# Softmax denominators of the second message layer: summed once for all edge tiles in front of the loop instead of tile by tile

## The chip, the cores and the metric

One core of one Trainium2 chip runs the whole program. The metric is the device time of one execution in microseconds (us). The kernel before has three timed runs and one execution that was recorded by the hardware profiler.

## The reference

The reference applies four residual blocks to a table x of 10000 nodes by 512 features, `x = x + layer(relu(layernorm(x)))`; each layer gathers and scatters over the same 5000 edges, sorted by destination. The part that is changed is the second layer, a graph attention with 8 heads of 64 features, cut here to its sums:

```
e = exp(e - e_max[dst])
e_sum = zeros((n, 8)).at[dst].add(e)
alpha = e / (e_sum[dst] + 1e-10)
msg = h_src * alpha[:, :, None]
out = zeros((n, 8, 64)).at[dst].add(msg).reshape(n, 512)
```

Since the denominator depends on the destination alone, the kernel sums `e * h_src` and `e` separately over the edges of a destination and divides at the end.

## The kernel before, in words

The program runs its stages one after another, each closed by a barrier over all engines (`Core.run`, L99 to L104). The stage concerned is `layer1_sums` (L1543). The 5000 edges lie in ET = 40 tiles of 128 rows (partitions), numbered 0 to 39 here; tiles come in EG = 10 groups of GROUP = 4, and `j` is a tile's place in its group and the number of its buffer.

The front of the stage works on the logits of all edges at once: they are turned on TensorE, running maxima are scanned on VectorE, ScalarE takes the exponential, the probabilities are turned back and copied to `logit` (L1662), and ScalarE and VectorE split them into a rounded part `Ph` (L1603) and a rest `Pl` (L1666). Every product on TensorE is made of such a rounded part and a rest, in two matmuls.

The loop then does for each tile:

- GpSimd (POOL in the profile) multiplies the messages by the probabilities, `Y` (L1619). It waits until the split of the tile that used this buffer four tiles earlier is done (`y_lo`, L1617).
- ScalarE copies Y to the rounded `Yh` (L1609).
- VectorE (DVE in the profile) makes the rest `Yl = Y - Yh`, the **split** (L1670).
- TensorE (PE in the profile) sums the tile's rows by destination: `match` of the tile is the fixed operand, 4 matmuls of 256 columns give the 512 features in two PSUM banks of `s` (L1741, L1742), and 2 matmuls of 8 columns give the denominators in columns 256 to 263 of the second bank (L1744, L1745). It counts `sum_ready` up on the last of these. Then 6 more matmuls add the same for the tiles' first destinations into the accumulator `c` (L1748 to L1752). Before a tile it waits for `y_lo` and for the result two tiles back to have left `s` (`scaled`, L1736).
- VectorE adds 1e-10 to the 8 denominators, `den` (L1673), takes the reciprocal, `inv` (L1675), and multiplies, `T` (L1677), which the sync engine stores to HBM (L1589).

VectorE's order is written out in `group` (L1688): the split runs two tiles ahead, so it is split of tile k+2, then den, inv and T of tile k, then split of tile k+3, and so on; the splits of tiles 0 and 1 stand in front of the loop (L1696, L1697). After the last tile the accumulator `c` is closed (L1754) and normed in the same way (L1703).

Of the kernel before, what the change touches and what calls it, by code (L numbers as in the profile page):

```python
# [10 lines left out]
ALU = mybir.AluOpType  # L11
ACT = mybir.ActivationFunctionType

P = 128
# [9 lines left out]
HEADS = 8  # L24
HD = F // HEADS
GW = F // 2
HALF = IN // 2
GROUP = 4
NEW = P - 1
ET = 40  # L30
EG = ET // GROUP
# [26 lines left out]
def over(ap, shape):  # L58
    return ap.broadcast_to(shape)
# [31 lines left out]
class Core:  # L91
# [14 lines left out]
    def sem(self, name):  # L106
        self.sems.append(self.nc.alloc_semaphore(name))
        return self.sems[-1]

    def sb(self, stack, name, shape, dt=F32):  # L110
        return stack.enter_context(self.nc.sbuf_tensor(name, shape, dt))
# [1431 lines left out]
def layer1_sums(nc, core, a, keep, msg, logit, match, T1):  # L1543

    sem = core.sem
# [2 lines left out]
    cols_ready, cols_out, topped, shifted, exped, back_ready = (sem("s_" + n) for n in ("cols", "colsout", "top", "shift", "exp", "back"))  # L1548
    prob_ready, p_hi, p_lo = sem("s_prob"), sem("s_phi"), sem("s_plo")
    init, weighed, y_hi, y_lo, sum_ready, row_ready = (sem("e_" + n) for n in ("init", "weighed", "yhi", "ylo", "sum", "row"))  # L1550
    den_step, scaled, go = (sem("e_" + n) for n in ("denstep", "scaled", "go"))
    stored = [sem(f"e_st{b}") for b in range(GROUP)]
    LW = (GW, GW + HEADS)
    RS = 2
    CH = EG * HEADS
    CW = GROUP * P
    with ExitStack() as st:
# [11 lines left out]
        Yh, Yl = sb("Yh", [P, GROUP, F], F32R), sb("Yl", [P, GROUP, F], F32R)  # L1569
        zeros = sb("zeros", [P, GW + HEADS])  # L1570
        heads = sb("heads", [P, ET, ET], F32R)
        den, inv = sb("den", [P, HEADS]), sb("inv", [P, HEADS])
        T = sb("T", [P, GROUP, F])
        turn = core.ps(st, "e_turn_ps", [P, 512])
        back = core.ps(st, "e_back_ps", [P, 512])
        s = core.ps(st, "e_s_ps", [P, 2 * RS, 512])
        c = core.ps(st, "e_c_ps", [P, 2, 512])
        half = HEADS // 2
        flat_prob = logit[:, :, :, :].rearrange("p j h g -> p (j h g)")

        with nc.Block() as block:
# [43 lines left out]
            def _(dve):  # L1625
# [43 lines left out]
                    dve.wait_ge(y_hi, g * GROUP + (j + 1))  # L1669
                    dve.tensor_tensor(Yl[:, j, :], Y[:, j, 0, :], Yh[:, j, :].bitcast(F32), ALU.subtract).then_inc(y_lo, 1)  # L1670

                def normed(out, acc, n, rows):
                    dve.tensor_scalar(den[0:rows, :], acc[0:rows, 1, GW:GW + HEADS], 1e-10, None, ALU.add).then_inc(den_step, 1)  # L1673
                    dve.wait_ge(den_step, n * 2 + 1)
                    dve.reciprocal(inv[0:rows, :], den[0:rows, :]).then_inc(den_step, 1)  # L1675
                    dve.wait_ge(den_step, n * 2 + 2)
                    dve.tensor_tensor(out.rearrange("p (a h d) -> p a h d", a=2, d=HD),  # L1677
                                      acc[0:rows, :, 0:GW].rearrange("p a (h d) -> p a h d", d=HD),
                                      over(inv[0:rows, :].rearrange("p (a h) -> p a h", a=2).unsqueeze(3), [rows, 2, half, HD]),
                                      ALU.mult).then_inc(scaled, 1)  # L1680

                def sums(g, j):
                    t = g * GROUP + j
                    dve.wait_ge(sum_ready, t + 1)
                    dve.wait_ge(stored[j], g * 16)
                    normed(T[:, j, :], s[:, 2 * (j % RS):2 * (j % RS) + 2, :], t, P)

                def group(g, last):  # L1688
                    for j in range(GROUP):
# [5 lines left out]

                split(0, 0)  # L1696
                split(0, 1)  # L1697
                with dve.Fori(0, EG - 1) as g:
                    group(g, False)
                group(EG - 1, True)  # L1700
                dve.wait_ge(row_ready, ET + GROUP + 1)
                dve.wait_ge(stored[0], 16 * EG)
                normed(T[0:ET, 0, :], c[0:ET, :, :], ET, ET)  # L1703

            @block.tensor
            def _(pe):
                for j in range(GROUP):
                    mm = pe.transpose(turn[0:CH, j * P:(j + 1) * P], flat_prob[:, j * CH:(j + 1) * CH], keep["ident"][:, :])
                mm.then_inc(turned, 1)
                pe.wait_ge(local, 2)  # L1710
                pe.wait_ge(linked, 2)
                for k, col in enumerate((top[:, CW - 1:CW], left[:, CW - 1:CW], top[:, 0:1], right[:, 0:1])):
                    mm = pe.matmul(turn[0:1, k * CH:(k + 1) * CH], col, keep["ident"][0:CH, 0:CH], start=True, stop=True)
                mm.then_inc(rows_ready, 1)
                pe.wait_ge(init, 2)
                pe.wait_ge(chained, 2)
                for k, row in enumerate((before[:, 0:CH], after[:, 1:CH + 1])):
                    mm = pe.matmul(back[0:CH, 320 + 2 * k:322 + 2 * k], row, keep["ident"][0:1, 0:2], start=True, stop=True)
                mm.then_inc(cols_ready, 1)
                pe.wait_ge(exped, 1)  # L1720
                for j in range(GROUP):
                    mm = pe.transpose(back[:, j * CH:(j + 1) * CH], L[:, j * P:(j + 1) * P], keep["ident"][0:CH, 0:CH])
                mm.then_inc(back_ready, 1)

                pe.sem_inc(y_lo, GROUP)
                pe.sem_inc(row_ready, GROUP)
                pe.sem_inc(scaled, RS)
                pe.wait_ge(init, 4)
                for h in range(2):
                    pe.matmul(c[0:ET, h, 0:LW[h]], zeros[:, 0:ET], zeros[:, 0:LW[h]], start=True, stop=False)  # L1730
                pe.wait_ge(p_lo, 1)
                for g in range(EG):
                    for j in range(GROUP):
                        t = g * GROUP + j
                        pe.wait_ge(y_lo, t + (1 + GROUP))
                        pe.wait_ge(scaled, t + 1)  # L1736
                        own = match[:, t, :]
                        head = heads[:, t, :]
                        for h in range(2):
                            w = slice(GW * h, GW * h + GW)  # L1740
                            pe.matmul(s[:, 2 * (j % RS) + h, 0:GW], own, Yh[:, j, w], start=True, stop=False)  # L1741
                            pe.matmul(s[:, 2 * (j % RS) + h, 0:GW], own, Yl[:, j, w], start=False, stop=True)  # L1742
                        share = s[:, 2 * (j % RS) + 1, GW:GW + HEADS]
                        pe.matmul(share, own, Ph[:, j, :, g], start=True, stop=False)  # L1744
                        pe.matmul(share, own, Pl[:, j, :, g], start=False, stop=True).then_inc(sum_ready, 1)  # L1745
                        for h in range(2):
                            w = slice(GW * h, GW * h + GW)
                            pe.matmul(c[0:ET, h, 0:GW], head, Yh[:, j, w], start=False, stop=False)  # L1748
                            pe.matmul(c[0:ET, h, 0:GW], head, Yl[:, j, w], start=False, stop=False)
                        share = c[0:ET, 1, GW:GW + HEADS]  # L1750
                        pe.matmul(share, head, Ph[:, j, :, g], start=False, stop=False)
                        pe.matmul(share, head, Pl[:, j, :, g], start=False, stop=False).then_inc(row_ready, 1)  # L1752
                for h in range(2):
                    mm = pe.matmul(c[0:ET, h, 0:LW[h]], zeros[:, 0:ET], zeros[:, 0:LW[h]], start=False, stop=True)  # L1754
                mm.then_inc(row_ready, 1)
# [1046 lines left out]
```

## Time and profile before

| | |
|---|---|
| median of 3 runs | 2776.52 us (2774.21 to 2776.92) |
| profiled execution, its own time | 2777.23 us |
| its span | 2775.5 us |
| busy: PE / PEld / DVE | 2393.4 / 2047.9 / 1568.3 us |
| busy: ACT / POOL | 1078.7 / 825.5 us |
| the loop of `layer1_sums` in the span | 1827.4 us (first product on POOL) to 1908.2 us (last product on DVE) |

PE is TensorE's matmuls, PEld its loads of the fixed operand, which run beside them. A busy share is an average over eight stages with different limits; this change touches one stage of some 100 us, so what it is worth has to be read from that stretch of the trace. The clock granted to TensorE changes between two levels, 1.2 GHz (0.50 in the trace) and 2.4 GHz (1.00).

### The profile page before, as it was taken

The numbers are of one execution on the slowest core, as the hardware profiler recorded it, in microseconds if no ns is written. First come the engines' busy times: TensorE is split into PE (matmuls) and PEld (weight loads), VectorE is DVE, ScalarE is ACT, GpSimd is POOL, SyncE is SP. The second block draws the span as 40 slices with busy tenths as digits, with TensorE's granted clock in tenths as the row PEclk, the third lists the DMA queues.
The fourth block names the chain that finished last, engine by engine and source line by source line (L and its number), as shares of the span: only waits on it lengthen the run. The fifth ranks groups of instructions, "written<-read, shape, count | busy, mean of one in ns | idle before, by whom it ended". The sixth has DMA issues, their size and how long they took to land. (4 is left out here: it accounts for less than half of the span.)

```text
span 2775.5 us, 39392 instructions
## 1 busy us (share of the span) xinstructions
PE 2393.4 (86%) x13443; PEld 2047.9 (74%) x13443; DVE 1568.3 (57%) x3060; ACT 1078.7 (39%) x1858; POOL 825.5 (30%) x684
## 2 busy tenths in 40 slices
PE   7889999999999899999999799955777348999465
PEld 7878888989989789999999688854232237777364
DVE  6733232332323566666666633385999657787554
ACT  2234333333433334333333356633665443333332
POOL 1001010101000211111111144345997345665566
PEclk9999999999999899999999889978888689999788
DMA  6101010101002333323333234324565584766444
GB/s 213 47 9 58 19 57 19 57 19 47 19 15 82 103 112 113 106 105 121 125 133 112 79 110 121 91 79 168 190 218 189 174 278 168 263 250 228 145 153 133
DMA packets 118895, 327.93 MB, mean 118 GB/s; under 512 B 25965, under 2 KB 39405, under 8 KB 100763
## 3 DMA queue, kind: packets, MB, share of 16 engines
q1 hardware_dynamic: 75186, 229.79, 23.0%
q0 software_dynamic: 42336, 97.19, 11.9%
q8 instruction: 39, 0.64, 0.1%
q14 instruction: 38, 0.30, 0.0%
q10 hardware_dynamic: 1296, 0.01, 0.0%
HBM read 245.35 MB, written 128.49 MB: 135 GB/s over the span
## 5 line engine op out<-in xcount | busy, mean ns | idle before, releaser
L137 PE MATMUL b_y_ps<-W23h,b_Rh 128*128 128x320 f32 x800 | 249.2, 311 | 0.0
L138 PE MATMUL b_y_ps<-W23l,b_Rh 128*128 128x320 f32 x800 | 246.0, 308 | 0.0
L139 PE MATMUL b_y_ps<-W23h,b_Rl 128*128 128x320 f32 x800 | 246.0, 308 | 0.0
L1055 POOL DMA_INDIRECT c_G<-T,c_idx x80 | 83.5, 1043 | 452.1 <-DVE c_U L1152 429.8
L137 PE MATMUL b_hid_ps<-b_hTh,W1h 128*128 128x512 f32 x500 | 201.1, 402 | 7.9 <-ACT b_Rh L668 7.9
L137 PE MATMUL c_u_ps<-W1h,c_hTh 128*128 128x320 f32 x640 | 201.2, 314 | 1.0 <-DVE c_U L1152 1.0
L139 PE MATMUL b_hid_ps<-b_hTh,W1l 128*128 128x512 f32 x500 | 199.9, 400 | 0.0
L138 PE MATMUL b_hid_ps<-b_hTl,W1h 128*128 128x512 f32 x500 | 199.9, 400 | 0.0
L138 PE MATMUL c_u_ps<-W1l,c_hTh 128*128 128x320 f32 x640 | 197.7, 309 | 0.0
L139 PE MATMUL c_u_ps<-W1h,c_hTl 128*128 128x320 f32 x640 | 197.7, 309 | 0.0
L766 DVE TENSOR_TENSOR b_Rl<-b_R,b_Rh 128x512 fp32r<-128x512 f32 x100 | 69.2, 692 | 226.9 <-ACT b_Rh L668 226.9
L608 POOL DMA_INDIRECT b_X<-in_x,b_idx x32 | 32.3, 1009 | 490.9 <-PE b_tp_ps L869 482.4
L1966 PE MATMUL n_z_ps<-n_G,n_D 128*128 128x512 f32 x160 | 98.9, 705 | 76.0 <-ACT n_D L1846 32.4
L137 PE MATMUL c_o_ps<-W1h,c_zh 128*128 128x512 f32 x400 | 163.2, 408 | 0.0
L138 PE MATMUL c_o_ps<-W1l,c_zh 128*128 128x512 f32 x400 | 158.0, 395 | 0.0
L139 PE MATMUL c_o_ps<-W1h,c_zl 128*128 128x512 f32 x400 | 157.8, 395 | 0.0
L1092 ACT ACTIVATE c_R<-c_tp_ps,c_b 128x512 f32<-128x512 f32 x100 | 69.0, 690 | 224.7 <-PE c_tp_ps L1235 224.7
L791 DVE TENSOR_TENSOR b_Yl<-b_y_ps,b_Yh 128x320 fp32r<-128x320 f32 x80 | 39.3, 491 | 202.8 <-ACT b_Yh L680 202.8
L138 PEld LDWEIGHTS b_y_ps<-W23l,b_Rh 128*128 128x128 f32 x800 | 150.1, 188 | 0.5
L137 PEld LDWEIGHTS b_y_ps<-W23h,b_Rh 128*128 128x128 f32 x800 | 150.0, 188 | 0.5
L139 PEld LDWEIGHTS b_y_ps<-W23h,b_Rl 128*128 128x128 f32 x800 | 149.9, 187 | 0.0
L667 ACT ACTIVATE b_R<-b_hid_ps,b 128x512 f32<-128x512 f32 x100 | 68.9, 689 | 184.1 <-PE b_hid_ps L139 173.5
(417 smaller groups left out, 6941.4 us busy)
## 6 DMA issues: line engine op xcount, KB each, us to landing
b_X<-in_x SPq DMA_DIRECT2D x21, 1024.0 KB, 5.2
x<-n_O SPq DMA_DIRECT2D x20, 1032.0 KB, 4.9
g_X<-x SPq DMA_DIRECT2D x20, 1032.0 KB, 6.9
x<-c_XB SPq DMA_DIRECT2D x20, 1028.0 KB, 4.5
n_X<-x SPq DMA_DIRECT2D x20, 1028.0 KB, 7.3
x<-g_O SPq DMA_DIRECT2D x20, 1024.0 KB, 3.8
c_XB<-in_x SPq DMA_DIRECT2D x19, 1024.0 KB, 5.4
out<-g_B SPq DMA_DIRECT2D x19, 1024.0 KB, 4.8
```

The lines of the kernel that those rows point to most:

```text
L137: pe.matmul(out, ah, bh, start=first, stop=False)
L138: pe.matmul(out, ah, bl, start=False, stop=False)
L139: return pe.matmul(out, al, bh, start=False, stop=last)
L608: pool.indirect_dma_start(X[:, i // GROUP, i % GROUP, :], None, a["x"][:, :], bass.IndirectOffsetOnAxis(idx[:, i:i + 1], 0), bounds_check= ...
L667: act.activation(R[:, :], hid[:, m % 2, :], ACT.Relu, bias=l0["b1"][:, m:m + 1]).then_inc(relu_ready, 1)
L766: dve.tensor_tensor(Rl[:, m, :], R[:, :], Rh[:, m, :].bitcast(F32), ALU.subtract).then_inc(hid_lo, 1)
L791: dve.tensor_tensor(Yl[:, t % 2, w], y[:, h, 0:HALF], Yh[:, t % 2, w].bitcast(F32), ALU.subtract).then_inc(y_out[h], 1)
L1055: pool.indirect_dma_start(G[:, i // GROUP, i % GROUP, :], None, T0[:, :], bass.IndirectOffsetOnAxis(idx[:, i:i + 1], 0), bounds_check=ROWS ...
L1092: act.activation(R[:, k % 2, :], tp[:, k % 2, :], ACT.Relu, bias=b3[:, c:c + 1]).then_inc(z_hi, 1)
L1966: pe.matmul(z[:, i, :], D[:, g % 2, j, :], G[:, g % RG, j, :], start=True, stop=False)
```

## The change

All 80 matmuls of 8 columns that sum the tiles' denominators stand in front of the tiles on TensorE and write 40 times 8 = 320 columns of the PSUM tile `turn`, which the front of the stage has done with. On VectorE one addition and one reciprocal over 128x320 replace the 40 pairs of 128x8; they stand after the two splits in front of the loop and wait for the new semaphore `shares_ready`. In the loop T reads its 8 columns of the wide `inv`. The closing tile of `c` keeps its own pair, with buffers of its own.

```diff
--- before.py
+++ after.py
@@ -1548,6 +1548,7 @@
     cols_ready, cols_out, topped, shifted, exped, back_ready = (sem("s_" + n) for n in ("cols", "colsout", "top", "shift", "exp", "back"))
     prob_ready, p_hi, p_lo = sem("s_prob"), sem("s_phi"), sem("s_plo")
     init, weighed, y_hi, y_lo, sum_ready, row_ready = (sem("e_" + n) for n in ("init", "weighed", "yhi", "ylo", "sum", "row"))
+    shares_ready = sem("e_shares")
     den_step, scaled, go = (sem("e_" + n) for n in ("denstep", "scaled", "go"))
     stored = [sem(f"e_st{b}") for b in range(GROUP)]
     LW = (GW, GW + HEADS)
@@ -1569,13 +1570,15 @@
         Yh, Yl = sb("Yh", [P, GROUP, F], F32R), sb("Yl", [P, GROUP, F], F32R)
         zeros = sb("zeros", [P, GW + HEADS])
         heads = sb("heads", [P, ET, ET], F32R)
-        den, inv = sb("den", [P, HEADS]), sb("inv", [P, HEADS])
+        den, inv = sb("den", [P, ET, HEADS]), sb("inv", [P, ET, HEADS])
+        den_last, inv_last = sb("denlast", [ET, HEADS]), sb("invlast", [ET, HEADS])
         T = sb("T", [P, GROUP, F])
         turn = core.ps(st, "e_turn_ps", [P, 512])
         back = core.ps(st, "e_back_ps", [P, 512])
         s = core.ps(st, "e_s_ps", [P, 2 * RS, 512])
         c = core.ps(st, "e_c_ps", [P, 2, 512])
         half = HEADS // 2
+        shares = turn[:, 0:ET * HEADS].rearrange("p (t h) -> p t h", h=HEADS)
         flat_prob = logit[:, :, :, :].rearrange("p j h g -> p (j h g)")
 
         with nc.Block() as block:
@@ -1669,21 +1672,17 @@
                     dve.wait_ge(y_hi, g * GROUP + (j + 1))
                     dve.tensor_tensor(Yl[:, j, :], Y[:, j, 0, :], Yh[:, j, :].bitcast(F32), ALU.subtract).then_inc(y_lo, 1)
 
-                def normed(out, acc, n, rows):
-                    dve.tensor_scalar(den[0:rows, :], acc[0:rows, 1, GW:GW + HEADS], 1e-10, None, ALU.add).then_inc(den_step, 1)
-                    dve.wait_ge(den_step, n * 2 + 1)
-                    dve.reciprocal(inv[0:rows, :], den[0:rows, :]).then_inc(den_step, 1)
-                    dve.wait_ge(den_step, n * 2 + 2)
+                def normed(out, acc, inverse, rows):
                     dve.tensor_tensor(out.rearrange("p (a h d) -> p a h d", a=2, d=HD),
                                       acc[0:rows, :, 0:GW].rearrange("p a (h d) -> p a h d", d=HD),
-                                      over(inv[0:rows, :].rearrange("p (a h) -> p a h", a=2).unsqueeze(3), [rows, 2, half, HD]),
+                                      over(inverse.rearrange("p o (a h) -> p (o a) h", a=2).unsqueeze(3), [rows, 2, half, HD]),
                                       ALU.mult).then_inc(scaled, 1)
 
                 def sums(g, j):
                     t = g * GROUP + j
                     dve.wait_ge(sum_ready, t + 1)
                     dve.wait_ge(stored[j], g * 16)
-                    normed(T[:, j, :], s[:, 2 * (j % RS):2 * (j % RS) + 2, :], t, P)
+                    normed(T[:, j, :], s[:, 2 * (j % RS):2 * (j % RS) + 2, :], inv[:, bass.ds(t, 1), :], P)
 
                 def group(g, last):
                     for j in range(GROUP):
@@ -1695,12 +1694,21 @@
 
                 split(0, 0)
                 split(0, 1)
+                dve.wait_ge(shares_ready, 1)
+                dve.tensor_scalar(den[:, :, :], shares, 1e-10, None, ALU.add).then_inc(den_step, 1)
+                dve.wait_ge(den_step, 1)
+                dve.reciprocal(inv[:, :, :], den[:, :, :]).then_inc(den_step, 1)
+                dve.wait_ge(den_step, 2)
                 with dve.Fori(0, EG - 1) as g:
                     group(g, False)
                 group(EG - 1, True)
                 dve.wait_ge(row_ready, ET + GROUP + 1)
                 dve.wait_ge(stored[0], 16 * EG)
-                normed(T[0:ET, 0, :], c[0:ET, :, :], ET, ET)
+                dve.tensor_scalar(den_last[:, :], c[0:ET, 1, GW:GW + HEADS], 1e-10, None, ALU.add).then_inc(den_step, 1)
+                dve.wait_ge(den_step, 3)
+                dve.reciprocal(inv_last[:, :], den_last[:, :]).then_inc(den_step, 1)
+                dve.wait_ge(den_step, 4)
+                normed(T[0:ET, 0, :], c[0:ET, :, :], inv_last[:, :].unsqueeze(1), ET)
 
             @block.tensor
             def _(pe):
@@ -1732,6 +1740,12 @@
                 for g in range(EG):
                     for j in range(GROUP):
                         t = g * GROUP + j
+                        pe.matmul(shares[:, t, :], match[:, t, :], Ph[:, j, :, g], start=True, stop=False)
+                        mm = pe.matmul(shares[:, t, :], match[:, t, :], Pl[:, j, :, g], start=False, stop=True)
+                mm.then_inc(shares_ready, 1)
+                for g in range(EG):
+                    for j in range(GROUP):
+                        t = g * GROUP + j
                         pe.wait_ge(y_lo, t + (1 + GROUP))
                         pe.wait_ge(scaled, t + 1)
                         own = match[:, t, :]
@@ -1739,10 +1753,8 @@
                         for h in range(2):
                             w = slice(GW * h, GW * h + GW)
                             pe.matmul(s[:, 2 * (j % RS) + h, 0:GW], own, Yh[:, j, w], start=True, stop=False)
-                            pe.matmul(s[:, 2 * (j % RS) + h, 0:GW], own, Yl[:, j, w], start=False, stop=True)
-                        share = s[:, 2 * (j % RS) + 1, GW:GW + HEADS]
-                        pe.matmul(share, own, Ph[:, j, :, g], start=True, stop=False)
-                        pe.matmul(share, own, Pl[:, j, :, g], start=False, stop=True).then_inc(sum_ready, 1)
+                            mm = pe.matmul(s[:, 2 * (j % RS) + h, 0:GW], own, Yl[:, j, w], start=False, stop=True)
+                        mm.then_inc(sum_ready, 1)
                         for h in range(2):
                             w = slice(GW * h, GW * h + GW)
                             pe.matmul(c[0:ET, h, 0:GW], head, Yh[:, j, w], start=False, stop=False)
```

On TensorE, where the tiles' loop begins, the program before has this order (`e_c_ps` is `c`, `e_s_ps` is `s`, the products on `e_zeros` open the accumulator):

```order
L1730 MATMUL e_c_ps<-e_zeros 40x264
L1741 MATMUL e_s_ps<-e_Yh,match 128x256
L1742 MATMUL e_s_ps<-e_Yl,match 128x256
L1741 MATMUL e_s_ps<-e_Yh,match 128x256
L1742 MATMUL e_s_ps<-e_Yl,match 128x256
L1744 MATMUL e_s_ps<-e_Ph,match 128x8
L1745 MATMUL e_s_ps<-e_Pl,match 128x8
L1748 MATMUL e_c_ps<-e_Yh,e_heads 40x256
```

With the change the same place reads as follows (`e_turn_ps` is `turn`; the second and third row here are the last of 40 such pairs):

```order
L1738 MATMUL e_c_ps<-e_zeros 40x264
...
L1743 MATMUL e_turn_ps<-e_Ph,match 128x8
L1744 MATMUL e_turn_ps<-e_Pl,match 128x8
L1755 MATMUL e_s_ps<-e_Yh,match 128x256
L1756 MATMUL e_s_ps<-e_Yl,match 128x256
L1755 MATMUL e_s_ps<-e_Yh,match 128x256
L1756 MATMUL e_s_ps<-e_Yl,match 128x256
L1760 MATMUL e_c_ps<-e_Yh,e_heads 40x256
```

All 80 products on `Ph` and `Pl` now precede the first product on `Yh`; a tile has 10 matmuls where it had 12.

On VectorE the entry of the loop reads before (two splits, then the loop's first tile):

```order
L1670 TENSOR_TENSOR e_Yl<-e_Y,e_Yh 128x512 x2
L1698 UNCONDITIONAL_BRANCH
L1698 ISA
L1670 TENSOR_TENSOR e_Yl<-e_Y,e_Yh 128x512
L1684 REGISTER_ALU
L1685 REGISTER_ALU
L1673 TENSOR_SCALAR e_den<-e_s_ps 128x8
L1674 ISA
L1675 RECIPROCAL e_inv<-e_den 128x8
L1676 REGISTER_ALU
L1677 TENSOR_TENSOR e_T<-e_s_ps,e_inv 128x512
```

and with the change:

```order
L1673 TENSOR_TENSOR e_Yl<-e_Y,e_Yh 128x512 x2
L1698 TENSOR_SCALAR e_den<-e_turn_ps 128x320
L1700 RECIPROCAL e_inv<-e_den 128x320
L1702 UNCONDITIONAL_BRANCH
L1702 ISA
L1673 TENSOR_TENSOR e_Yl<-e_Y,e_Yh 128x512
L1683 REGISTER_ALU
L1684 REGISTER_ALU
L1676 ISA
L1676 TENSOR_TENSOR e_T<-e_s_ps,e_inv 128x512
```

The wide pair stands between the second and the third split, so the third split waits behind it; inside the loop T follows the split directly.

## Rows read from the trace of the kernel before

**Rows 1.** Timeline just behind the stage, GpSimd: start us, us, engine, line, operation, names.
```profile
1911.25 5.29 POOL L1827 MEMSET n_G<- 128x2048 f32 x3 [13.19 <-POOLq L104]
```

**Rows 2.** Groups of instructions, 1829 to 1907 us, TensorE: busy, mean ns, idle before.
```profile
L1741 PE MATMUL e_s_ps<-e_Yh,match 128*128 128x256 f32 x80 | 24.8, 331 | 20.3 <-DVE e_T L1677 17.8 <-issue 2.5
```

**Rows 3.** Waits, 1840 to 1897 us: in total, times, longest.
```profile
POOL e_Y L1619 <- DVE e_Yl L1670: 24.9, 30, 0.8
```

**Rows 4.** Timeline in the middle of the loop, VectorE and GpSimd.
```profile
1857.34 1.06 POOL L1619 TENSOR_TENSOR e_Y<-msg,logit 128x512 f32 x1 [0.83 <-DVE e_Yl L1670]
1858.01 0.94 DVE L1670 TENSOR_TENSOR e_Yl<-e_Y,e_Yh 128x512 fp32r<-128x512 f32 x1
1859.23 1.06 POOL L1619 TENSOR_TENSOR e_Y<-msg,logit 128x512 f32 x1 [0.83 <-DVE e_Yl L1670]
1859.30 0.69 DVE L1677 TENSOR_TENSOR e_T<-e_s_ps,e_inv 128x512 f32<-128x512 f32 x1
1859.90 0.94 DVE L1670 TENSOR_TENSOR e_Yl<-e_Y,e_Yh 128x512 fp32r<-128x512 f32 x1
...
1860.77 0.15 DVE L1673 TENSOR_SCALAR e_den<-e_s_ps 128x8 f32<-128x8 f32 x1
...
1861.19 0.69 DVE L1677 TENSOR_TENSOR e_T<-e_s_ps,e_inv 128x512 f32<-128x512 f32 x1
```

**Rows 5.** Timeline of the loop's first tiles, VectorE and GpSimd.
```profile
1831.16 1.51 POOL L1619 TENSOR_TENSOR e_Y<-msg,logit 128x512 f32 x1
1831.88 1.33 DVE L1670 TENSOR_TENSOR e_Yl<-e_Y,e_Yh 128x512 fp32r<-128x512 f32 x1
...
1836.57 1.06 POOL L1619 TENSOR_TENSOR e_Y<-msg,logit 128x512 f32 x1
...
1836.65 1.53 DVE L1670 TENSOR_TENSOR e_Yl<-e_Y,e_Yh 128x512 fp32r<-128x512 f32 x1
```

**Rows 6.** Timeline, loads for the 8-column matmuls: tile 0, then a middle tile.
```profile
1831.16 0.33 PEld L1744 LDWEIGHTS e_s_ps<-e_Ph,match 128*128 128x128 f32 x1
1831.37 0.33 PEld L1745 LDWEIGHTS e_s_ps<-e_Pl,match 128*128 128x128 f32 x1
...
1862.46 0.19 PEld L1744 LDWEIGHTS e_s_ps<-e_Ph,match 128*128 128x128 f32 x1
1862.58 0.19 PEld L1745 LDWEIGHTS e_s_ps<-e_Pl,match 128*128 128x128 f32 x1
```

**Rows 7.** An earlier run of 8-column matmuls (L1480): ns min/median/max, first and last start.
```profile
L1480 PEld LDWEIGHTS d_proj_ps<-d_diag,d_X x64: 286/333/333, 1599.4 to 1612.8; 128*128 128x128 f32 x64
L1480 PE MATMUL d_proj_ps<-d_diag,d_X x64: 361/361/380, 1599.4 to 1612.9; 128*128 128x8 f32 x64
```

**Rows 8.** Busy time by stretch: PE, PEld, DVE, ACT, POOL, then the granted clock.
```profile
1599.00:1613.00 14.00, 13.59 (x64) 13.59 (x65) 2.29 (x1) 6.55 (x8) 0.03 (x1) 0.50 0.11 34
1834.90:1840.00 5.10, 3.38 (x33) 3.25 (x31) 4.96 (x10) 1.86 (x3) 3.79 (x4) 1.00 0.28 103
```

**Rows 9.** Single lines on VectorE: ns min/median/max, first and last start.
```profile
L1675 DVE RECIPROCAL e_inv<-e_den x41: 195/203/206, 1833.3 to 1907.3; 128x8 f32<-128x8 f32 x40, 40x8 f32<-40x8 f32 x1
...
L390 DVE RECIPROCAL dis<-a_root x1: 646/646/646, 138.6 to 138.6; 128x80 f32<-128x80 f32 x1
...
L1662 DVE COPY logit<-e_back_ps x1: 492/492/492, 1826.0 to 1826.0; 128x320 f32<-128x320 f32 x1
```

**Rows 10.** Timeline, VectorE in front of the loop.
```profile
1827.47 1.34 DVE L1666 TENSOR_TENSOR e_Pl<-logit,e_Ph 128x320 fp32r<-128x320 f32 x1 [0.53 <-ACT e_Ph L1603]
```

**Rows 11.** Timeline of the last tiles, where GpSimd has no more work.
```profile
1897.67 0.94 DVE L1670 TENSOR_TENSOR e_Yl<-e_Y,e_Yh 128x512 fp32r<-128x512 f32 x1
...
1899.57 0.68 DVE L1670 TENSOR_TENSOR e_Yl<-e_Y,e_Yh 128x512 fp32r<-128x512 f32 x1
...
1904.68 0.19 PEld L1741 LDWEIGHTS e_s_ps<-e_Yh,match 128*128 128x128 f32 x1 [0.34 <-issue]
...
1907.54 0.68 DVE L1677 TENSOR_TENSOR e_T<-e_c_ps,e_inv 40x512 f32<-40x512 f32 x1
```

## The prediction

> **What bounds the kernel now.** I first asked whether this stage is on the path at all. It is closed by a barrier, and behind it GpSimd had stood idle for 13.19 us before its first work of the next stage [rows 1]: whatever the stage's end moves, the program's end moves by as much, unless the next stage is waiting for something else, and I see nothing of that kind. So only this stage has to be worked out, against the profiled execution's 2777.23 us (0.7 us above the median of 2776.52).
>
> Next, the loop. TensorE is idle 20.3 us in front of its tiles and waits there for T, VectorE's last operation on a tile [rows 2], so TensorE is not the bound. VectorE looks like it: in the timeline it is never idle: den starts at 1860.77, T at 1861.19, so den and inv take 0.42 us of each tile's 1.89 us (T to T, 1859.30 to 1861.19) [rows 4]. Read that way, the change takes 0.42 us from every tile.
>
> But look at how long the split takes. It lasts 0.94 us in the middle of the loop [rows 4] and 0.68 us at the end, when GpSimd has finished [rows 11]. And look at where it ends: the product on GpSimd that starts at 1859.23 ends at 1860.29, and the split that starts at 1859.90 ends at 1860.84, 0.55 us after it [rows 4]. In the first tiles the split that starts at 1836.65 lasts 1.53 us and ends at 1838.18; the product beside it ended at 1837.63, again 0.55 us earlier [rows 5]. The one at 1831.88 ends at 1833.21, 0.54 us after a product that ended at 1832.67 [rows 5]. The split's start doesn't matter, then; it stands until the product is over and needs 0.55 us from there. T, in contrast, takes 0.69 us beside a product [rows 4], and about that (0.68 us, with 40 rows) without one [rows 11].
>
> The product in turn waits for the split: 30 times, 24.9 us [rows 3]; GpSimd is four tiles ahead, all its buffers are full, and it starts 0.28 us after each split's end (1858.95 to 1859.23) [rows 4]. So the loop is a closed ring of two engines: 0.28 us to start the product, 1.06 us for the product, 0.55 us for the split behind it, together 1.89 us, which is exactly the interval of the products (1857.34 to 1859.23) [rows 4]. Den, inv and T lie beside the product.
>
> The Trainium skill says so as a rule ("SBUF — State Buffer", Who interferes with whom): a VectorE instruction with two SBUF inputs and a GpSimd instruction that reads SBUF exclude each other for a whole instruction, and one that has at most one SBUF input is free of it. By that rule the loop keeps 1.89 us and the sum is the one below; if the split ran at its own speed beside the product, the loop would shorten as in the second rival. The trace agrees with the rule by the 0.55 us in all three places.
>
> **The change part by part.** Tiles are numbered from 0; "split 2" is the split of tile 2.
>
> *The loop.* Without den and inv, T follows the split at once and the next split is issued 0.61 us after T was (1859.30 to 1859.90) [rows 4], about 0.53 us after the last split's end, where it was 0.95 us. The product still starts at 0.28 us, so it is still first, and the split still ends 1.89 us after the one before. Removing 40 den and 40 inv is worth **nothing** in the loop; the split merely stands longer, about 1.36 us instead of 0.94. What hides the 0.42 us is the product's 1.06 us; if it went away, they would count in full. The 2 matmuls per tile that leave TensorE lie in its idle time too. At half clock, where loads are 0.21 us apart [rows 6], its 10 loads of a tile take at most 2.1 us, which over the two or three tiles that it may last is half a microsecond; the range has room for it.
>
> *The sums in front.* 80 matmuls of 8 columns, each with its own load of 128x128. The price depends on the clock. At half clock two such loads are 0.21 us apart (1831.16, 1831.37), at full clock 0.12 (1862.46, 1862.58) [rows 6]. There is an almost equal run of work in this program: 64 such pairs, first load at 1599.4, last at 1612.8, which is 13.4 / 63 = 0.213 us each [rows 7], and the granted clock was 0.50 over all of it, although TensorE was busy 13.59 of 14.00 us [rows 8]. I take that one, since it is the same work for as long. TensorE may start when Pl is done, 1827.47 + 1.34 = 1828.81 [rows 10], say 1828.9. The last load starts 79 x 0.213 = 16.8 us later, at 1845.7; its matmul starts 0.1 us later and lasts 0.36 us [rows 7]: shares are ready at **1846.2**. Nothing hides this: VectorE has done splits 0 and 1 by 1831.8 and waits. While it waits, GpSimd fills its four buffers, so the ring starts in its locked form at once.
>
> *The wide pair.* Den over 128x320 out of PSUM: a copy of that shape took 0.49 us [rows 9]. For inv no row has 320 columns: 8 take 0.203 us and 80 take 0.646 us [rows 9], 6.15 ns for each further column, so 320 take 0.646 + 240 x 0.00615 = 2.12 us. Bounds: no less than the 0.65 us of 80 columns, no more than four times that, 2.6 us. Both and their gaps end at 1848.95. Split 2 then runs without a product beside it, 0.68 us [rows 11], and ends at **1849.7**. TensorE's first tiles are ready by then.
>
> *Against before.* Split 4 ended at 1838.18 [rows 5], and split 36 at 1897.67 + 0.94 = 1898.61 [rows 11]. Now split 36 ends 34 intervals after split 2: 1849.7 + 34 x 1.89 = 1914.0. That is **+15.4 us**.
>
> *The last tiles.* With GpSimd done, VectorE runs unblocked and here the removed pairs count. After split 36 it issues T, split, T, split, T, split, T, 0.61 us apart from 0.07 us before that split's end; the last of these, T of tile 37, ends at 4.27 us, and TensorE's tile 39 starts 0.12 us later, at 4.4 where it was 1904.68 - 1898.61 = 6.07 [rows 11]. From there to the end of the last product on VectorE (1908.22) it was 3.54 us [rows 11], less 0.23 us for the two matmuls that are gone. 7.7 us instead of 9.6: **-1.9 us**.
>
> *Sum:* +15.4 - 1.9 = +13.5 us, 2790.7 against the profiled execution and **2790.0** against the median. A measurement of this kernel can tell about 0.2%, 5.6 us, from no change.
>
> **The rivals.**
>
> *The clock comes up during the sums.* In the run before TensorE had full clock from 1834.9 on [rows 8], behind wide matmuls. If it comes up there too, 28 loads run at 0.213 us and 52 at 0.115 us: 6.0 + 6.0 = 12.0 us instead of 17, so the time is 2785.0. All 80 at full clock would take 9.2 us, 2782.3. For it: the engine is as busy. Against it: rows 8. The Trainium skill's rule for loads ("TensorE: Matmul & The Clock Gate", LDWEIGHTS) is the column count over 1.2, in ns: 107 ns, 8.5 us for the 80 and about 2781.6 as an estimate; the trace has that speed only at full clock and twice it at half. Chance 0.13.
>
> *VectorE is the bound after all.* Then each interval loses 0.42 us, 1.47 us is left and 34 x 0.42 = 14.3 us come back: 2775.7, no change. For it: VectorE's gapless timeline, and that in the first tiles, with GpSimd not yet four tiles ahead, a split came straight behind another (1831.88) [rows 5]. Against it: the split's ends in rows 4 and 5, and the full buffers at the loop's entry. Chance 0.07.
>
> *Faster.* Relieved of den and inv, VectorE stays clear of GpSimd's products, and the split takes 0.68 us in all tiles as it does in the last ones [rows 11]. The loop then runs at T plus split, 0.61 + 0.61 = 1.22 us, and 34 x 0.67 = 22.8 us come back: 2767.2. It decides from an interval of 1.33 us down, since (13.5 + 5.6) / 34 = 0.56 us must come off each. Against it: the product with its start alone is 0.28 + 1.06 = 1.34 us. Chance 0.04.
>
> *T blocks the product.* T now starts before the product, not after it. If it held the product up until its end, 0.62 us after the split's, each interval would grow by 0.34 us, and 34 of them to 2801.6. Against it: T isn't slowed beside a product, which speaks for no shared resource. Chance 0.04.
>
> **How the numbers follow.** My forecast keeps 0.72. The range 2782 to 2793 takes in the forecast and the clock rival, 0.85 together: its lower end is all loads at full clock, its upper end the reciprocal's upper bound and some 2.5 us for handovers and for the next stage meeting another phase of the clock. Faster 0.04 (third rival), same 0.07 (second), slower 0.89 (the rest).
>
> **What would show it.** 80 loads on TensorE between 1829 and 1846 with a granted clock of 0.50; one reciprocal of about 2.1 us; products on GpSimd still 1.89 us apart; splits of 1.36 us, ending 0.55 us after a product. The forecast is wrong if the products come less than 1.8 us apart in the loop, or if the loads come 0.12 us apart.

## The result, and the profile after

The changed kernel takes 2790.45 us (median of 6 runs, 2783.64 to 2794.27) against 2775.36 us for the kernel before in the same comparison (6 runs, 2772.15 to 2776.92). The ratio is 1.0056, with a 95% interval from 1.0044 to 1.0067: slower by 12 to 19 us. The forecast was 2790.0 us and slower. The profiled execution takes 2790.89 us, 13.7 us more than that of before.

From the page of the changed kernel, the span and section 1. VectorE's, ScalarE's and GpSimd's busy times have hardly moved from those in the table of before. TensorE's matmuls and its loads show 8.9 and 11.3 us more; a load for an 8-column matmul takes 0.33 us in front of the loop (below), where it took 0.19 us in a middle tile of before [rows 6]. None of these busy times tells what lies on the path, and so where 13.6 us of span come from:

```profile
span 2789.1 us, 39278 instructions
PE 2402.3 (86%) x13443; PEld 2059.2 (74%) x13443; DVE 1569.5 (56%) x2982; ACT 1078.7 (39%) x1858; POOL 825.5 (30%) x684
```

The loads of the sums in front (L1743 and L1744; ns min/median/max, first and last start), and then the busy time of a stretch in it (PE, PEld, DVE, ACT, POOL, granted clock):

```profile
L1743 PEld LDWEIGHTS e_turn_ps<-e_Ph,match x40: 288/333/333, 1828.3 to 1844.9; 128*128 128x128 f32 x40
L1744 PEld LDWEIGHTS e_turn_ps<-e_Pl,match x40: 333/333/333, 1828.4 to 1845.1; 128*128 128x128 f32 x40
```
```profile
1829.00:1845.00 16.00, 16.00 (x77) 16.00 (x76) 2.00 (x2) 1.85 (x3) 5.08 (x5) 0.50 0.00 1
```

80 loads from 1828.3 to 1845.1 are 16.8 / 79 = 0.213 us each, with the clock at 0.50 throughout, as in the row that the forecast went by [rows 7, 8]. VectorE is busy 2.00 of these 16 us: it waits.

VectorE and GpSimd at the entry of the loop, timeline of the changed kernel (start us, us, engine, line, operation, names, idle before and what ended it):

```profile
1845.53 0.49 DVE L1698 TENSOR_SCALAR e_den<-e_turn_ps 128x320 f32<-128x320 f32 x1 [14.39 <-PE e_turn_ps L1744]
1846.05 2.15 DVE L1700 RECIPROCAL e_inv<-e_den 128x320 f32<-128x320 f32 x1
1848.43 0.69 DVE L1673 TENSOR_TENSOR e_Yl<-e_Y,e_Yh 128x512 fp32r<-128x512 f32 x1 [0.23 <-DVE e_inv L1700]
1849.04 0.68 DVE L1676 TENSOR_TENSOR e_T<-e_s_ps,e_inv 128x512 f32<-128x512 f32 x1
1849.64 1.37 DVE L1673 TENSOR_TENSOR e_Yl<-e_Y,e_Yh 128x512 fp32r<-128x512 f32 x1
1850.94 0.68 DVE L1676 TENSOR_TENSOR e_T<-e_s_ps,e_inv 128x512 f32<-128x512 f32 x1
1851.54 1.37 DVE L1673 TENSOR_TENSOR e_Yl<-e_Y,e_Yh 128x512 fp32r<-128x512 f32 x1
```
```profile
1849.41 1.06 POOL L1622 TENSOR_TENSOR e_Y<-msg,logit 128x512 f32 x1 [15.33 <-DVE e_Yl L1673]
1851.30 1.06 POOL L1622 TENSOR_TENSOR e_Y<-msg,logit 128x512 f32 x1 [0.83 <-DVE e_Yl L1673]
```

These are the counterparts of [rows 4]. The split is issued at 1849.64, earlier behind the last one than before, and stands 1.37 us where it stood 0.94. It ends at 1851.01, 0.54 us after the product beside it (1849.41 + 1.06 = 1850.47). The products still come 1.89 us apart, and GpSimd's idle time before each is the 0.83 us that it was. VectorE has been relieved of two operations per tile and shows it only as a longer third one. T now starts before the product, 1850.94 against 1851.30, and the product still takes 1.06 us: T does not hold it up.

The last tiles, against [rows 11]: split 36 and the last product on VectorE.

```profile
1912.01 1.37 DVE L1673 TENSOR_TENSOR e_Yl<-e_Y,e_Yh 128x512 fp32r<-128x512 f32 x1
...
1920.40 0.68 DVE L1676 TENSOR_TENSOR e_T<-e_c_ps,e_invlast 40x512 f32<-40x512 f32 x1
```

From the end of split 36 (1913.38) to the end of the last product (1921.08) it is 7.7 us, where it was 9.6.

### The profile page after: what moved, and what is told of

It reads as the page before. It is cut to its first block and busy times, and to the rows that moved or that the text cites. A ratio compares the mean times of both kernels' runs of the same rounds, so it can differ in the third digit from the quotient of the medians.

```text
span 2789.1 us, 39278 instructions
## 1 busy us (share of the span) xinstructions
PE 2402.3 (86%) x13443; PEld 2059.2 (74%) x13443; DVE 1569.5 (56%) x2982; ACT 1078.7 (39%) x1858; POOL 825.5 (30%) x684
```

## The experiments

Two questions stood behind the forecast. Is it the exclusion between GpSimd's product and VectorE's split that holds the loop at 1.89 us? And is the front of sums paid in full? Seven kernels went at them. For all of them the table gives two times: the median of the runs with the difference to the kernel before of the same comparison, and, from the profiled execution alone, the time from GpSimd's first product to the end of VectorE's last one, which leaves the rest of the program out, and the interval of the splits (from the end of split 4 to that of split 36, divided by 32).

| kernel | median us | to before, us | first product to last, us | interval, us |
|---|---|---|---|---|
| before | 2775.36 | | 80.8 | 1.89 |
| changed | 2790.45 | +15.1 | 94.3 | 1.89 |
| pair gone | 2760.66 | -13.1 | 63.9 | 1.47 |
| GpSimd held back | 2774.25 | +0.5 | 80.4 | 1.47 |
| split reads PSUM | 2764.67 | -9.1 | 70.7 | 1.20 |
| den three times | 2774.96 | +1.2 | 81.5 | 1.89 |
| den on ScalarE | 2760.06 | -15.4 | 65.9 | 1.47 |
| rounded sums only | 2779.22 | +3.7 | 85.7 | 1.89 |
| wide sums | 2785.78 | +10.3 | 89.7 | 1.89 |

The kernel before measured 2773.72 us (20 runs) beside pair gone, GpSimd held back, split reads PSUM and den three times, and 2775.50 us (15 runs) beside the last three. The medians scatter by some us against the stretch; the stage alone starts between 1824.4 and 1828.9 us in these profiles. What is said below of a few us rests on the stretch.

**Pair gone** (the kernel before without den and inv; the division is left out).

```diff
+                dve.memset(inv[:, :], 1.0).then_inc(den_step, 1)
...
                 def normed(out, acc, n, rows):
-                    dve.tensor_scalar(den[0:rows, :], acc[0:rows, 1, GW:GW + HEADS], 1e-10, None, ALU.add).then_inc(den_step, 1)
-                    dve.wait_ge(den_step, n * 2 + 1)
-                    dve.reciprocal(inv[0:rows, :], den[0:rows, :]).then_inc(den_step, 1)
-                    dve.wait_ge(den_step, n * 2 + 2)
...
+                dve.wait_ge(den_step, 1)
                 split(0, 0)
```

> The kernel before with den and inv taken out of the loop and nothing put in front: T multiplies by ones (the division by the denominators is left out; the sums on TensorE stay). Theory (products on GpSimd and splits on VectorE exclude each other, and the ring is locked at 1.89 us only while GpSimd is four tiles ahead): the split is now issued 0.53 us after the one before it ended, inside the 0.92 us that a product queued behind that split still needs, so the two take turns at 0.92 + 0.55 = 1.47 us, GpSimd never gets four ahead, and the time is about 2775.4 - 35 x 0.42 = 2761. If TensorE's slow first tiles let GpSimd slip ahead, the loop locks at 1.89 us and the time is 2773. Rival (the locked ring is the only form): 1.89 us, 2773. Rival (VectorE's own work bounds the loop): 1.47 us, 2761.

Measured: 2760.66 us, ratio 0.9944 (0.9925 to 0.9963). Its groups from 1825 to 1925 us (busy, mean ns, idle before) and its timeline on both engines:

```profile
L1619 POOL TENSOR_TENSOR e_Y<-msg,logit 128x512 f32 x40 | 58.1, 1489 | 39.9 <-DVE logit L1665 39.9
```
```profile
1860.11 0.94 DVE L1671 TENSOR_TENSOR e_Yl<-e_Y,e_Yh 128x512 fp32r<-128x512 f32 x1
1860.98 0.68 DVE L1674 TENSOR_TENSOR e_T<-e_s_ps,e_inv 128x512 f32<-128x512 f32 x1
1861.58 0.95 DVE L1671 TENSOR_TENSOR e_Yl<-e_Y,e_Yh 128x512 fp32r<-128x512 f32 x1
...
1859.01 5.90 POOL L1619 TENSOR_TENSOR e_Y<-msg,logit 128x512 f32 x4
```

GpSimd's products now read 1.49 us each without a pause, VectorE's splits come 1.47 us apart: the two engines hand the shared resource to each other at once, and each instruction's duration includes its wait for the other. So the ring has a second form, and 1.89 us isn't the price of the exclusion alone. This refutes the rival that the locked form is the only one. It doesn't separate the theory from "VectorE's own work bounds the loop", which gives the same 1.47 us.

**GpSimd held back** (the changed kernel with one wait more).

```diff
+                weigh(0)
+                pool.wait_ge(den_step, 2)
-                with pool.Fori(0, EG) as g:
+                with pool.Fori(0, EG - 1) as g:
+                    weigh(g + 1)
```

Here `weigh(g)` is the old body of GpSimd's loop, the four products of group g.

> The changed kernel with one wait more: GpSimd makes the four products of group 0 and then waits for the wide reciprocal before it goes on, so that it isn't two further products ahead when the loop starts. No work is added or removed. Theory: products and splits take turns, 1.47 us a tile over the 34 tiles, splits of 1.33 to 1.37 us and products of 1.50 us in the trace, 2790.4 - 34 x 0.42 = 2776. Rival (the locked ring is the only form): 1.89 us a tile and 2790 or more. Rival (VectorE's own work bounds the loop): VectorE's work is the same, so nothing changes, 2790.

Measured: 2774.25 us (10 runs, 2767.29 to 2777.31), ratio 0.9995 (0.9985 to 1.0005) against before. By the medians it is 16 us under the changed kernel, by the stretch 13.9 us (94.3 to 80.4). Its timeline, and GpSimd's products behind the added wait:

```profile
1849.63 0.69 DVE L1679 TENSOR_TENSOR e_Yl<-e_Y,e_Yh 128x512 fp32r<-128x512 f32 x1 [0.23 <-DVE e_inv L1706]
1850.24 0.68 DVE L1682 TENSOR_TENSOR e_T<-e_s_ps,e_inv 128x512 f32<-128x512 f32 x1
1850.84 0.94 DVE L1679 TENSOR_TENSOR e_Yl<-e_Y,e_Yh 128x512 fp32r<-128x512 f32 x1
1851.71 0.68 DVE L1682 TENSOR_TENSOR e_T<-e_s_ps,e_inv 128x512 f32<-128x512 f32 x1
1852.31 0.94 DVE L1679 TENSOR_TENSOR e_Yl<-e_Y,e_Yh 128x512 fp32r<-128x512 f32 x1
...
1849.87 5.77 POOL L1623 TENSOR_TENSOR e_Y<-msg,logit 128x512 f32 x4 [16.61 <-DVE e_inv L1706]
```
```profile
L1623 POOL TENSOR_TENSOR e_Y<-msg,logit 128x512 f32 x36 | 52.7, 1500 | 16.6 <-DVE e_inv L1706 16.6
```

This is the run that decides. Not an instruction of work is different from the changed kernel; a wait was added; and 14 us are gone. With the same work on VectorE the interval is 1.47 us here and 1.89 us there, so VectorE's work doesn't set it. What sets it is how far GpSimd is ahead when the loop starts. Queued one product behind the split, it takes its turn; with all four buffers full it waits for the split to end, starts 0.28 us later, and always comes in before VectorE's next split.

**Split reads PSUM** (the changed kernel; the rests of the products are left out of the sums).

```diff
+                dve.memset(back[:, :], 0.0)
...
-                    dve.tensor_tensor(Yl[:, j, :], Y[:, j, 0, :], Yh[:, j, :].bitcast(F32), ALU.subtract).then_inc(y_lo, 1)
+                    dve.tensor_tensor(Yl[:, j, :], back[:, :], Yh[:, j, :].bitcast(F32), ALU.subtract).then_inc(y_lo, 1)
```

> The changed kernel with the split's first input read from a PSUM bank of zeros and old values instead of from Y (the rests of the products are left out of the sums); same shape, same waits, one SBUF input instead of two, and one memset of the bank at the stage's start. Theory (exclusion by the second SBUF input): the split no longer stands for the product, 0.7 us instead of 1.37, the loop runs at T plus split, about 1.25 us, up to 1.35 if GpSimd's product with its start bounds it: 2790.4 - 34 x 0.54 to 0.64 = 2769 to 2772. Rival (the product's end releases the split through some wait in the program): splits of 1.37 us, 1.89 us a tile, 2790.

Measured: 2764.67 us, ratio 0.9966 (0.9951 to 0.998). Its groups and its timeline:

```profile
L1622 POOL TENSOR_TENSOR e_Y<-msg,logit 128x512 f32 x40 | 42.5, 1068 | 60.6 <-DVE logit L1668 39.9 <-DVE e_Yl L1674 16.2
L1674 DVE TENSOR_TENSOR e_Yl<-e_back_ps,e_Yh 128x512 fp32r<-128x512 f32 x40 | 27.2, 679 | 1.1 <-ACT e_Yh L1612 0.9 <-DVE e_inv L1701 0.2
```
```profile
1859.46 0.68 DVE L1677 TENSOR_TENSOR e_T<-e_s_ps,e_inv 128x512 f32<-128x512 f32 x1
1860.06 0.68 DVE L1674 TENSOR_TENSOR e_Yl<-e_back_ps,e_Yh 128x512 fp32r<-128x512 f32 x1
1860.66 0.68 DVE L1677 TENSOR_TENSOR e_T<-e_s_ps,e_inv 128x512 f32<-128x512 f32 x1
...
1863.65 0.68 DVE L1674 TENSOR_TENSOR e_Yl<-e_back_ps,e_Yh 128x512 fp32r<-128x512 f32 x1
```

With one SBUF input in place of two, same shape and same waits, the split takes 0.68 us beside a product that takes 1.07 us, and neither feels the other. All waits of the program are what they were, so it was the operand. The Trainium skill has a rule for this ("SBUF — State Buffer", Who interferes with whom): two SBUF inputs exclude a GpSimd instruction that reads SBUF, and at most one, outside VectorE's two-port modes, doesn't. The trace agrees: 0.68 us here, 1.37 us in the changed kernel. The interval, 1.20 us, is shorter than the 1.25 to 1.35 expected, and the median lies below the 2769 to 2772: T and split follow each other 0.60 us apart. Products still start 0.28 us behind a split's end (the split that ends at 1864.33, the product that starts at 1864.61), but the product before is running until 1864.46 meanwhile, and the split no longer waits for it. So the 0.28 us of the start and the 1.06 us of the product aren't paid one after the other, and their sum, 1.34 us, is no floor of the loop.

**Den three times** (the kernel before with more work).

```diff
+                    dve.tensor_scalar(more[0:rows, 0, :], acc[0:rows, 1, GW:GW + HEADS], 1e-10, None, ALU.add)
+                    dve.tensor_scalar(more[0:rows, 1, :], acc[0:rows, 1, GW:GW + HEADS], 1e-10, None, ALU.add)
                     dve.tensor_scalar(den[0:rows, :], acc[0:rows, 1, GW:GW + HEADS], 1e-10, None, ALU.add).then_inc(den_step, 1)
```

`more` is a spare buffer that nobody reads.

> The kernel before with den computed three times per tile, twice into a spare buffer: 0.36 us more work on VectorE per tile. Theory (locked ring): the split is issued 1.31 us after the last one ended, still before the product ends at 1.34 us, so the interval stays 1.89 us; only the first and the last tiles pay, 1 to 3 us: 2777 to 2779. Rival (VectorE's own work bounds the loop): 40 x 0.36 = 14.4 us, 2790.

Measured: 2774.96 us, ratio 1.0002 (0.9993 to 1.0012), that is -1.9 to +3.3 us. Its timeline:

```profile
1859.89 0.15 DVE L1674 TENSOR_SCALAR e_more<-e_s_ps 128x8 f32<-128x8 f32 x1
1859.97 0.15 DVE L1675 TENSOR_SCALAR e_more<-e_s_ps 128x8 f32<-128x8 f32 x1
1860.04 0.15 DVE L1676 TENSOR_SCALAR e_den<-e_s_ps 128x8 f32<-128x8 f32 x1
...
1861.07 0.78 DVE L1671 TENSOR_TENSOR e_Yl<-e_Y,e_Yh 128x512 fp32r<-128x512 f32 x1
```

The added work was mis-sized: without a wait between them, such operations start 0.08 us apart, so a tile got 0.15 us more and not 0.36. The rival's price is therefore 40 x 0.15 = 6 us, and that is still outside the interval. The split shrank to 0.78 us from 0.94 by what was put in front of it, and the interval stayed at 1.89. VectorE has slack in the locked ring in both directions.

**Den on ScalarE** (the kernel before with one of the pair moved, the variant that the runs above point to). The rounding of a group's tiles now stands in a function `rounded`, and ScalarE's loop reads:

```diff
+                def denominator(g, j):
+                    act.wait_ge(sum_ready, g * GROUP + (j + 1))
+                    act.activation(den[:, j, :], s[:, 2 * (j % RS) + 1, GW:GW + HEADS], ACT.Relu, bias=tiny[:, 0:1]).then_inc(den_ready, 1)
...
+                with act.Fori(0, EG - 1) as g:
+                    for j in range(GROUP):
+                        denominator(g, j)
+                        rounded(g + 1, j)
...
-                    dve.tensor_scalar(den[0:rows, :], acc[0:rows, 1, GW:GW + HEADS], 1e-10, None, ALU.add).then_inc(den_step, 1)
-                    dve.wait_ge(den_step, n * 2 + 1)
-                    dve.reciprocal(inv[0:rows, :], den[0:rows, :]).then_inc(den_step, 1)
-                    dve.wait_ge(den_step, n * 2 + 2)
+                    dve.reciprocal(inv[0:rows, v, :], den[0:rows, j, :]).then_inc(den_step, 1)
+                    dve.wait_ge(den_step, n + 1)
```

`tiny` holds 1e-10, `den` has a buffer for each tile of a group and `inv` three; VectorE now waits for ScalarE's `den_ready` in place of TensorE's `sum_ready`, and the closing tile of `c` keeps its den on VectorE.

> The kernel before with den moved to ScalarE (one operation of 128x8 per tile in front of the rounding of the tile four further on); inv and T stay on VectorE, the sums stay in the tiles. Theory (two forms of the ring, decided by whether the split is issued before a queued product ends, 0.92 us behind the last split): with inv alone in the way the split is issued 0.77 us behind the last one, so products and splits take turns at 1.47 us and the time is that of the run without the pair plus almost nothing: 2761 to 2763. If ScalarE's den comes late, or the slow first tiles on TensorE let GpSimd get four tiles ahead, the ring locks at 1.89 us and the time is 2773. Rival (VectorE's own work bounds the loop): 0.18 us less per tile, 2767.

Measured: 2760.06 us (5 runs, 2758.06 to 2760.73), ratio 0.9943 (0.9929 to 0.9957). Its timeline:

```profile
1860.28 0.71 DVE L1686 TENSOR_TENSOR e_Yl<-e_Y,e_Yh 128x512 fp32r<-128x512 f32 x1
1860.92 0.19 DVE L1689 RECIPROCAL e_inv<-e_den 128x8 f32<-128x8 f32 x1
1861.14 0.69 DVE L1691 TENSOR_TENSOR e_T<-e_s_ps,e_inv 128x512 f32<-128x512 f32 x1
1861.75 0.71 DVE L1686 TENSOR_TENSOR e_Yl<-e_Y,e_Yh 128x512 fp32r<-128x512 f32 x1
...
1861.37 0.27 ACT L1614 ACTIVATE e_den<-e_s_ps,e_tiny 128x8 f32<-128x8 f32 x1 [0.24 <-PE e_s_ps L1761]
1861.98 0.62 ACT L1610 CAST e_Yh<-e_Y 128x512 fp32r<-128x512 f32 x1 [0.34 <-POOL e_Y L1634]
```

This is the fastest kernel that computes all of the layer: 15 us under before, and by the medians 30 us under the changed one. 0.18 us less work on VectorE took 0.42 us off each interval, since the split is now issued at 1861.75, 0.76 us behind the last one's end (1860.99), before the queued product is over. VectorE's work as the bound would have given 2767 us by the expectation, which took 0.18 us off 1.89. But that 1.89 us holds the split's wait for the product. Where no product stands beside them, the splits of this kernel end 1.43 us apart (1884.46 and 1885.89, tiles 38 and 39), so here VectorE's own work and the taking of turns, 1.47 us, are almost the same and this run can't tell them apart. It shows that the ring left the locked form; that VectorE's work isn't the bound rests on the run with GpSimd held back.

**Rounded sums only** (the changed kernel; the rests Pl are left out of the denominators).

```diff
-                        pe.matmul(shares[:, t, :], match[:, t, :], Ph[:, j, :, g], start=True, stop=False)
-                        mm = pe.matmul(shares[:, t, :], match[:, t, :], Pl[:, j, :, g], start=False, stop=True)
+                        mm = pe.matmul(shares[:, t, :], match[:, t, :], Ph[:, j, :, g], start=True, stop=True)
```

> The changed kernel with only the 40 matmuls on Ph in front (the rests Pl are left out of the denominators). Theory (the sums in front are paid in full, 0.213 us a load at a granted clock of 0.50, and the loop stays locked at 1.89 us): 40 x 0.213 = 8.5 us less than the changed kernel, 2782. Rival (the front is not the price; the changed kernel loses its time in the loop): 2790.

Measured: 2779.22 us (10 runs, 2776.32 to 2785.68), ratio 1.0019 (1.001 to 1.0029). The median is 11 us under the changed kernel's, more than the 8.5 expected; the stretch from the first product to the last fell from 94.3 to 85.7 us, 8.6 us. In the profiled executions, 13.5 us apart (2790.89 and 2777.36), 2.3 us lie in front of GpSimd's first product (1826.80 and 1824.52) and 2.6 us behind the stretch; what made them isn't known. The loads, and what VectorE waited:

```profile
L1743 PEld LDWEIGHTS e_turn_ps<-e_Ph,match x40: 287/333/333, 1826.0 to 1834.3; 128*128 128x128 f32 x40
```
```profile
1834.71 0.49 DVE L1698 TENSOR_SCALAR e_den<-e_turn_ps 128x320 f32<-128x320 f32 x1 [5.86 <-PE e_turn_ps L1743]
```

VectorE's wait went from 14.39 to 5.86 us, by 8.53 us, which is 40 loads of 0.213: every load in front is on the path.

**Wide sums** (the changed kernel; the denominators are left out and what T is multiplied with has no meaning).

```diff
-        shares = turn[:, 0:ET * HEADS].rearrange("p (t h) -> p t h", h=HEADS)
+        shares = back[:, 0:ET * HEADS].rearrange("p (t h) -> p t h", h=HEADS)
...
-                        pe.matmul(shares[:, t, :], match[:, t, :], Ph[:, j, :, g], start=True, stop=False)
-                        mm = pe.matmul(shares[:, t, :], match[:, t, :], Pl[:, j, :, g], start=False, stop=True)
+                        wide = match[:, 2 * (t % 20):2 * (t % 20) + 2, :]
+                        pe.matmul(back[:, 0:256], match[:, t, :], wide, start=True, stop=False)
+                        mm = pe.matmul(back[:, 0:256], match[:, t, :], wide, start=False, stop=True)
```

`back` is another PSUM bank.

> The changed kernel with its 80 matmuls in front given 256 moving columns of match instead of 8 of Ph and Pl, into another PSUM bank (the denominators are left out; what is divided by is of no meaning). The loads are the same 80. If the granted clock depends on how much the matmuls stream, it rises after a few us, as it did in the kernel before about 4.5 us behind the first tile's wide matmuls, and then the loads come 0.115 us apart: 4.5 us with 21 loads, then 59 x 0.115 = 6.8 us, 11.3 us instead of 17, and 2785. If the clock stays at 0.50 all the same, 256 columns at half clock cost 0.213 us as the load does, and the time is the changed kernel's, 2790.

Measured: 2785.78 us, ratio 1.004 (1.0025 to 1.0055). Busy time by stretch (as above, the granted clock behind POOL):

```profile
1827.00:1833.00 6.00, 6.00 (x29) 6.00 (x30) 2.46 (x2) 1.93 (x4) 5.66 (x5) 0.50 0.00 0
1833.00:1839.00 6.00, 6.00 (x52) 6.00 (x52) 0.00 (x0) 0.00 (x0) 0.00 (x0) 1.00 0.01 3
```

The same 80 loads, with 32 times the columns to stream, take 12.2 us (1826.8 to 1839.0) in place of 16.8: the first 6 us of them at a granted clock of 0.50, the rest, from 1833.0 on, at 1.00. Under the 8-column matmuls of the changed kernel, with TensorE busy 16.00 of 16.00 us as well, the clock was at 0.50 to the last load. Expected were 11.3 us, with the clock coming up 4.5 us behind the first load; it came up 6.2 us behind it. The loop behind them is locked as before, 1.89 us a tile, and the stretch is 4.6 us shorter than the changed kernel's (94.3 to 89.7), as the loads are.

## Why the prediction was right, point by point

- *The stage alone moves, and the end with it.* Right. From the first product to the last it is 13.5 us longer (80.8 to 94.3), and the profiled executions differ by 13.7. The forecast had +13.5. That the median, 2790.45, lies within half a microsecond of the forecast 2790.0 is partly luck: single runs reach from 2783.64 to 2794.27 us, and the medians of this comparison differ by 15.1.
- *The loop gains nothing.* Right, and it was the step on which the sign hung. Forecast were 1.89 us an interval and splits of 1.36 us; the trace has 1.89 and 1.37. That VectorE isn't the bound was only argued from where splits end. Its own rows had one thing more: in the last tiles of before, with no product beside them, the splits end 1.64 us apart (1898.61 and 1900.25) [rows 11], not 1.89. The second rival took 0.42 us off 1.89 and so counted waiting as work. A split at its own speed beside the product is the third rival, 1.22 us, and not the second, as the prediction says once; the run with the PSUM operand has 1.20. The run with GpSimd held back shows that VectorE's work isn't the bound, since the work is unchanged, and the one with the PSUM operand shows that the splits wait by their second SBUF input.
- *The sums in front, 16.8 us at half clock.* Right to the tenth, by the earlier run of 8-column matmuls. The clock rival had the chance 0.13; what would have brought it in is shown by the wide sums (12.2 us, where 12.0 had been worked out).
- *The wide pair.* Den took 0.49 us as the copy did; inv 2.15 us for the 2.12 read off two smaller ones. From the start of den to the start of split 2 it took 2.90 us (1845.53 to 1848.43), where the sum has 1849.7 - 0.68 - 1846.2 = 2.82: behind inv VectorE was idle 0.23 us.
- *The last tiles, -1.9 us.* 9.6 to 7.7 us, as worked out.
- *The other rivals.* "Faster" didn't come: the splits stand 1.37 us and not 0.68. But the reason given against it, that the product with its start takes 1.34 us, doesn't hold, as the interval of 1.20 us with the PSUM operand shows; what kept the split from 0.68 us is its second SBUF input. "T blocks the product" didn't come either: the product takes 1.06 us behind a T that started 0.36 us earlier.
- *"The ring starts in its locked form at once."* Right, but its weight wasn't seen. The text took the locked form as a given of this loop and the 14.3 us of the second rival as something only VectorE as the bound could bring. The runs show that the front does two things: it costs 16.5 us (by difference of the stretches of pair gone and GpSimd held back, both at 1.47 us, 63.9 and 80.4), and by making VectorE wait it lets GpSimd fill its buffers, which costs another 13.9 us (80.4 to 94.3). Without that the change would have been neutral (80.4 against 80.8), by a mechanism that no rival named.
- *Why before was locked.* Not asked in the prediction, though its first tiles show it. Split 3 ends at 1835.69, and the product that had queued behind it is over at 1836.61, 0.92 us later, the same 0.92 = 1.47 - 0.55 us as in the fast form. Den, inv and T keep split 4 until 1836.65 [rows 5], 0.96 us behind split 3's end, so it comes 0.04 us too late. The next product is first, and split 4 stands until 1838.18. So GpSimd makes two products for one split and gets ahead, until it has to wait for a buffer for the first time, in front of 1838.45; from there on the ring is locked. With 0.76 us (den on ScalarE) the split comes in time. No run lies between 0.76 and 0.95 us, so the limit of 0.92 us is read off the durations.

The rows for this, from the timeline of the kernel before:

```profile
1834.17 1.52 DVE L1670 TENSOR_TENSOR e_Yl<-e_Y,e_Yh 128x512 fp32r<-128x512 f32 x1
...
1835.11 1.50 POOL L1619 TENSOR_TENSOR e_Y<-msg,logit 128x512 f32 x1
...
1838.45 1.06 POOL L1619 TENSOR_TENSOR e_Y<-msg,logit 128x512 f32 x1 [0.82 <-DVE e_Yl L1670]
```

## What to carry to other kernels

Where two engines exclude each other, don't read the bound off which is gaplessly busy: look where their instructions end relative to each other's, since waiting for the resource is counted as busy in these traces. Such a pair can settle in a fast and a slow form with the same work, and which one it is depends on a few hundredths of a microsecond and on who had filled its buffers at the start; a long wait put in front of the loop can choose the slow one. And many tiny matmuls gathered in one place cost their loads at whatever clock TensorE has there, on the path if nobody has other work; spread over the tiles they had lain in TensorE's idle time.

## What the runs showed that was not expected

None of this stood in the prediction; the first three points were expected by the time their own runs were made.

- The same instructions run at 1.47 or 1.89 us a tile, by one wait at the start (2774.25 against 2790.45 us).
- Taking 0.18 us of work per tile off VectorE gave 0.42 us per tile.
- 80 loads with 256-column matmuls behind them took 12.2 us, with 8-column ones 16.8 us: the granted clock rose at 1833.0 in the one, behind 6 us in which TensorE was busy throughout, and stayed at 0.50 in the other.
- Small operations on VectorE that read the same input and don't wait for each other start 0.08 us apart, though each lasts 0.15 us.
